# Decoder block on one core: new orders of the pipeline's stages, new shared PSUM banks, and two heads in the 32 rows of a values' product

**Profiler page.** One profiled execution on the slowest core, in us unless ns is written; L12 is line 12 of the kernel. 1 busy time (PEld: TensorE's weight loads), 2 busy tenths in 40 slices (PEclk: granted clock), 3 DMA queues, 4 the chain that ended last, 5 costly groups with the idle time before them and its releaser, 6 DMA issues.

```text
span 525.6 us, 13729 instructions
## 1 busy us (share of the span) xinstructions
PE 446.2 (85%) x4508; PEld 303.0 (58%) x4508; DVE 354.0 (67%) x1236; ACT 295.0 (56%) x951; POOL 201.1 (38%) x247
## 2 busy tenths in 40 slices
PE   4758999998979979979989988577899989989993
PEld 3324555655545535545555555356677777777783
DVE  4564667778758758757777675885566666656585
ACT  1126777878757758757777856641444544434430
POOL 8602030022153153152213325653255555555572
PEclk9969999999989999988999989769899999989998
DMA  7600001001010010020111012512322222221194
GB/s 199 161 12 14 32 3 52 10 32 38 19 67 23 18 67 23 19 68 17 34 58 34 18 44 81 175 47 62 78 83 80 76 79 81 77 78 57 44 345 132
DMA packets 41604, 34.69 MB, mean 66 GB/s; under 512 B 6464, under 2 KB 36432, under 8 KB 41536
## 3 DMA queue, kind: packets, MB, share of 16 engines
q1 hardware_dynamic: 36478, 24.51, 16.2%
q0 software_dynamic: 4320, 8.99, 5.1%
q10 hardware_dynamic: 738, 0.33, 0.2%
HBM read 17.26 MB, written 12.09 MB: 56 GB/s over the span
## 4 chain that ended last, share of the span: by engine, by line
PE 64%; DVE 14%; ACT 8%; issue 7%; another core or an unknown queue 4%; POOL 1%; DMA 0%; SPq 0%; ACTq 0%; DVEq 0%; POOLq 0%
PE ps_scores L855 7%; PE ps_shared L723 6%; PE ps_scores L677 6%; ACT probs L949 5%; PE ps_scores L706 5%; PE ps_shared L863 4%; PE ps_shared L872 4%; PE ps_scores L809 4%; PE ps_shared L660 3%; PE ps_scores L702 3%; PE ps_shared L773 2%; PE ps_scores L847 2%; PE ps_scores L711 2%; PE ps_scores L684 2%
## 5 line engine op out<-in xcount | busy, mean ns | idle before, releaser
L610 POOL DMA_INDIRECT ys<-ctx_t,xload x71 | 69.0, 972 | 66.7 <-ACT ctx_t L1044 50.3
L949 ACT ACTIVATE probs<-ps_scores 128x512 f32<-128x512 f32 x128 | 73.4, 612 | 14.8 <-PE ps_scores L711 14.8
L597 POOL TENSOR_TENSOR x1b<-x,bias 128x128 f32<-128x128 f32 x32 | 14.6, 456 | 159.7 <-DVE x L1178 159.6
L591 POOL DMA_INDIRECT xs<-xrow,posu x64 | 64.2, 1003 | 27.4 <-DVE rsum L1279 13.8
L855 PE MATMUL ps_scores<-wide,xe 128*128 x213 | 69.2, 435 | 1.1 <-DVE xe L1351 1.1
L945 ACT ACTIVATE s_copy<-ps_scores 128x512 f32<-128x512 f32 x64 | 37.5, 598 | 38.4 <-PE ps_scores L684 30.3
L1157 DVE TENSOR_REDUCE negmax<-ps_scores 128x4 f32<-128x512 f32 x64 | 42.8, 676 | 19.7 <-PE ps_scores L684 17.3
L1362 DVE COPY probs<-ps_shared 128x256 f32<-128x256 f32 x71 | 30.1, 424 | 33.9 <-PE ps_shared L863 19.2
L1034 ACT ACTIVATE xe<-ps_scores 128x128 fp32r<-128x128 f32 x71 | 19.8, 278 | 50.3 <-PE ps_scores L847 38.5
L872 PE MATMUL ps_shared<-wd,probs 128*128 x284 | 44.2, 279 | 0.1
L677 PE MATMUL ps_scores<-wide,qk 32*128 32x512 f32 x256 | 38.0, 664 | 6.7 <-ACT probs L949 4.4
(11 more groups left out here) (219 smaller groups left out, 1034.2 us busy)
## 6 DMA issues: line engine op xcount, KB each, us to landing
xload<-xs SPq DMA_DIRECT2D x71, 66.0 KB
wide<-qk SPq DMA_DIRECT2D x64, 64.0 KB, 1.9
wide<-ys SPq DMA_DIRECT2D x8, 512.0 KB, 8.6
ctx_t<-in_ctx SPq DMA_DIRECT2D x32, 64.0 KB, 2.0
out_x<-res SPq DMA_DIRECT2D x8, 256.0 KB, 3.1
ys<-ctx_t,xload POOLq DMA_INDIRECT x71
wd<-in_L_ffn_w_down SPq DMA_DIRECT2D x8, 128.0 KB, 3.4
xs<-xrow,posu POOLq DMA_INDIRECT x64
```

The source lines that it names most:

```text
L591: pool.indirect_dma_start(out=xs, out_offset=bass.IndirectOffsetOnAxis(ap=posu[:, g % 2, k, u:u + 1], axis=0), in_=xrow[:, g % 2, k, u, :] ...
L610: pool.indirect_dma_start(out=ys, out_offset=bass.IndirectOffsetOnAxis(ap=xload_i[:, i % XL, C + 1:C + 2], axis=0), in_=ybuf[:, i % 4, :], ...
L949: act.activation(probs[:, b % 2, j * HJ:(j + 1) * HJ, :].rearrange("p a t -> p (a t)"), SC[score_bank(("scores_t", b), j)][:], ACT.Exp)\
```

**Timings so far.**

| | before |
|---|---|
| time, median of 3 | 529.59 us (526.58 to 530.22) |
| the profiled execution: its time | 527.34 us |
| its span | 525.6 us |
| TensorE busy (matmuls) | 446.2 us (85%) |
| VectorE busy | 354.0 us (67%) |
| ScalarE busy | 295.0 us (56%) |
| GpSimd busy | 201.1 us (38%) |
| mean granted clock of TensorE | 0.942 of full speed |

**Computes.**

```python
qkv = x @ W_attn.T + b_attn
q, k, v = (to_heads(t) for t in jnp.split(qkv, 3, axis=-1))      # 16 heads of 8 channels
q, k = q * f, k * f
att = jnp.einsum('bhqd,bhkd->bhqk', q, k) * (1.0 / math.sqrt(HD))
att = jax.nn.softmax(jnp.where(causal, att, jnp.finfo(att.dtype).min), axis=-1)
y = jnp.einsum('bhqk,bhkd->bhqd', att, v)
y = y.transpose(0, 2, 1, 3).reshape(Bs, Ts, Cs) @ W_proj.T + b_proj
```

**Patch.** The lists of stages of SyncE, TensorE, ScalarE and VectorE have a new order, and the shared banks are dealt out anew. Two heads now share the 32 rows of a values' product: the values of a pair stand as [8 channels, one, 7 zeros | 16 zeros | 8 channels, one, 7 zeros], the first head of a pair multiplies with the first 32 columns of it and the second with the last 32, and both products are added up in the same 32 rows of PSUM. There are still 16 products of 128 columns for a sequence, but they fill 256 columns instead of 512: the copy to `yu` is half as wide, and two transposes take the place of four. VectorE waits for one semaphore more before the statistics of a group.

```diff
+VH = VW // 2
+VP = 3 * VH
...
     "PE": [
-        ("turn_max", -5, None, None),
-        ("scores", -4, None, None),
-        ("xout", -10, None, None),
-        ("turn_ffn", -11, None, None),
+        ("scores", -3, None, None),
+        ("turn_ffn", -10, None, None),
+        ("xscores", -8, None, None),
+        ("turn_y", -6, None, None),
+        ("values", -5, None, None),
+        ("xout", -9, None, None),
+        ("turn_x2", -7, None, None),
+        ("scores_t", -4, None, None),
+        ("router", -10, None, None),
+        ("attn_out", -6, None, None),
+        ("project_v", -1, None, None),
+        ("tall_sums", -5, None, None),
+        ("project", 0, 0, 0),
+        ("ranks", -14, None, 0),
+        ("gate_up", -42, None, None),
+        ("xproject", -7, None, None),
+        ("project", 0, 1, 0),
+        ("turn_x", 1, None, 0),
+        ("turn_max", -3, None, None),
+        ("turn_xprobs", -8, None, None),
+    ],
+    "ACT": [
         ("xscores", -9, None, None),
         ("turn_x2", -8, None, None),
-        ("turn_y", -7, None, None),
-        ("values", -6, None, None),
-        ("scores_t", -5, None, None),
-        ("project_v", -2, None, None),
-        ("router", -11, None, None),
-        ("attn_out", -7, None, None),
-        ("gate_up", -42, None, None),
-        ("tall_sums", -6, None, None),
-        ("turn_xprobs", -9, None, None),
-        ("ranks", -15, None, 0),
-        ("turn_x", 0, None, 0),
-        ("xproject", -8, None, None),
-        ("project", -1, 0, 0),
-        ("project", -1, 1, 0),
-    ],
-    "ACT": [
-        ("rstd_x", 2, None, 0),
-        ("turn_x2", -8, None, None),
-        ("route", -15, None, 0),
-        ("turn_y", -7, None, None),
-        ("values", -6, None, None),
-        ("xscores", -9, None, None),
         ("rstd_ffn", -10, None, None),
         ("exps", -5, 0, None),
+        ("exps", -5, 1, None),
         ("project_v", -2, None, None),
-        ("exps", -5, 1, None),
         ("exps", -5, 2, None),
-        ("turn_xprobs", -9, None, None),
         ("exps", -5, 3, None),
         ("turn_x", 0, None, 0),
+        ("rstd_x", 3, None, 0),
+        ("turn_max", -4, None, None),
+        ("xproject", -8, None, None),
+        ("split", -31, None, None),
         ("rstd_xattn", -7, None, None),
-        ("turn_max", -4, None, None),
-        ("split", -27, None, None),
-        ("weights", -39, None, None),
-        ("xproject", -8, None, None),
+        ("route", -14, None, 0),
+        ("weights", -42, None, None),
+        ("turn_xprobs", -9, None, None),
         ("copy", -3, 2, None),
         ("turn_ffn", -10, None, None),
+        ("turn_y", -6, None, None),
         ("copy", -3, 3, None),
+        ("values", -5, None, None),
     ],
     "DVE": [
+        ("split", -37, None, None),
+        ("row_max", 0, 1, None),
         ("xscores", -5, None, None),
-        ("weights", -36, None, None),
-        ("route", -11, None, 0),
+        ("xout", -6, None, None),
+        ("row_max", 0, 2, None),
         ("row_max", 0, 3, None),
+        ("turn_xprobs", -5, None, None),
         ("router", -7, None, None),
         ("attn_out", -3, None, None),
-        ("turn_xprobs", -5, None, None),
         ("tall_sums", -2, None, None),
+        ("norm_x_stats", 8, None, 0),
+        ("turn_x", 1, None, 0),
         ("norm_ffn", -6, None, None),
-        ("norm_x_stats", 8, None, 0),
+        ("route", -10, None, 0),
         ("ranks", -11, None, 0),
-        ("turn_x", 2, None, 0),
+        ("weights", -39, None, None),
         ("project", 3, 0, 0),
         ("project", 3, 1, 0),
         ("norm_xattn", -3, None, None),
         ("row_max", 1, 0, None),
-        ("xout", -5, None, None),
-        ("row_max", 1, 1, None),
-        ("split", -31, None, None),
-        ("row_max", 1, 2, None),
     ],
...
-BANK = {"turn_xprobs": 2, "turn_x": 3, "turn_y": 2, "xproject": 0, "attn_out": 3, "values": 3, "xscores": 1, "turn_ffn": 3, "xout": 2, "turn_max": 2, "project_v": 2, "tall_sums": 1, "router": 0, "turn_x2": 0, "ranks": 3, "project": (3, 1)}
+BANK = {"turn_xprobs": 1, "turn_x": 0, "turn_y": 0, "xproject": 3, "attn_out": 3, "values": 1, "xscores": 3, "turn_ffn": 2, "xout": 2, "turn_max": 2, "project_v": 0, "tall_sums": 1, "router": 2, "turn_x2": 0, "ranks": 0, "project": (2, 0)}
...
-        vst = sb("vst", [T, GB, NH, VW])
+        vst = sb("vst", [T, GB * NH * VW])
+        v_pairs = vst[:, 0:GB * NH // 2 * VP].rearrange("p (u a v) -> p u a v", u=GB, v=VP)
+        v_parts = vst[:, 0:GB * NH // 2 * VP].rearrange("p (a r s) -> p a r s", r=3, s=VH)
...
-        yu = sb("yu", [T, NJ * T])
+        yu = sb("yu", [T, 2 * T])
...
                 w.bank_read(("project_v", b))
-                for j in range(NJ):
-                    for i in range(HJ):
-                        h = j * HJ + i
-                        mm = pe.matmul(bank[VW * i:VW * (i + 1), j * T:(j + 1) * T], vst[:, b % 4, h, :],
-                                       probs[:, b % 2, h, :], start=True, stop=True, skip_group_check=True)
+                for r in range(2):
+                    for half in range(2):
+                        for i in range(4):
+                            pair = half * 4 + i
+                            mm = pe.matmul(bank[VW * i:VW * (i + 1), half * T:(half + 1) * T],
+                                           v_pairs[:, b % 4, pair, r * VH:r * VH + VW], probs[:, b % 2, 2 * pair + r, :],
+                                           start=(r == 0 and half == 0), stop=(r == 1 and half == 1), skip_group_check=True)
                 mm.then_inc(put_bank(("values", b)), 1)
 
             def tall_sums(b):
                 bank = w.bank_free(("tall_sums", b))
                 w.bank_read(("values", b))
-                for j in range(NJ):
-                    mm = pe.transpose(bank[:, j * T:(j + 1) * T], yu[:, j * T:(j + 1) * T], ident[:])
+                for half in range(2):
+                    mm = pe.transpose(bank[:, half * T:(half + 1) * T], yu[:, half * T:(half + 1) * T], ident[:])
...
-                act.activation(yu[:], bank[:], ACT.Copy).then_inc(drain, 1)
+                act.activation(yu[:], bank[:, 0:2 * T], ACT.Copy).then_inc(drain, 1)
...
-                heads = bank[:].rearrange("p (h v) -> p h v", v=VW)
+                heads = bank[:, 0:2 * T].rearrange("p (h v) -> p h v", v=VH)
```

More of the change, by code:

```diff
@@ L59 @@
     "SP": [
[L60 to L63, removed]
+        ("project", 14, 1, 0),
+        ("turn_x2", 10, None, None),
+        ("project", 16, 0, 0),
+        ("turn_max", 14, None, None),
     ],
@@ L310, in build @@
         ypair = x3T[:].rearrange("p (b c) -> p b c", b=B)
-        wgu_raw = [m[:, 0:4 * 2 * FF].rearrange("p (e f) -> p e f", e=4) for m in (vst[:].rearrange("p u h v -> p (u h v)"), flat)]
+        wgu_raw = [m[:, 0:4 * 2 * FF].rearrange("p (e f) -> p e f", e=4) for m in (vst[:], flat)]
         xload = sb("xload", [T, XL, RW])
@@ L318, in build @@
         yload = wide[:, 0:B * 2 * C].bitcast(fp32).rearrange("p (b r) -> p b r", b=B)
-        vflat = vst[:].rearrange("p u h v -> p (u h v)")
+        vflat = vst[:]
         xsilu = vflat[:, 0:768].rearrange("p (n f) -> p n f", n=3)
@@ L559, in _ @@
             const(pool.memset(vst[:], 0.0))
-            const(pool.memset(vst[:, :, :, HD:HD + 1], 1.0))
+            const(pool.memset(v_parts[:, :, 0:3:2, HD:HD + 1], 1.0))
             assert consts[0] == CONSTS + STORES
@@ L938, in project_v @@
                     act.wait_ge(const_ready, CONSTS + STORES)
-                act.activation(vst[:, b % 4, :, 0:HD], bank[:, 0:C].rearrange("p (h d) -> p h d", d=HD), ACT.Copy)\
+                act.activation(v_parts[:, b % 4 * NH // 2:(b % 4 + 1) * NH // 2, 0:3:2, 0:HD],
+                               bank[:, 0:C].rearrange("p (a r d) -> p a r d", r=2, d=HD), ACT.Copy)\
                     .then_inc(drain, 1)
@@ L1073, in group_stats @@
                     dve.wait_ge(x_in[1], 16)
+                w.ge(x_stats, g)
                 for u in range(GB):
```

**Estimate beforehand.** TensorE, together with the loop where scores' products wait for ScalarE's exponentials, was taken to bound the attention and routing pipeline. 529.6 - 3 - 10 - 3 = 513.6 us, raised to 517 us for closer waits; range 507 to 528 us.

**Effect.** Run time went down by 5.2%.

The kernel after takes 502.01 us (median of 4, 499.5 to 502.42) beside 529.23 us for the kernel before on the same chip: a ratio of 0.948, 95% interval 0.944 to 0.953. It saves 27 us where 12.6 us were forecast, and lies under the range.

What follows compares the result with a forecast made beforehand.

Steps and rivals of the forecast that it cites:

- the slots of the pipeline to be alike: Pipeline of attention and routing: some 36 slots of about 8.9 us.
- The wait of turn_y: TensorE, between scores and scores_t: half of 16.5 us in 27 slots saved, 0.3 us per slot, 10 us over 32.
- Two transposes of four: TensorE: 0.22 us per sequence removed, all gained only in the slot with projections, nothing under the exponentials; 3 us counted.
- The second projection's bank: TensorE: second projection no longer shares a bank with tall_sums, saving 0.46 us in one slot of four, 3 us.
- The depth of the pipeline: Stages of attention and routing: depth in slots stays the same, so filling and draining stay too.
- the experts behind: Experts behind the attention and routing pipeline: untouched by the change.
- The waits that were feared: Closer waits, turn_xprobs behind VectorE's read of tall_sums above all, lose some of the gain: 517 us, not 513.6.
- the way to the other side: TensorE waits for turn_ffn's copy and tall_sums' bank, 0.6 us per slot beyond savings: about 536 us; slower: chance 0.07.

**Why the prediction was wrong.**

The direction was right, the size was not: 12.6 us were forecast and 27 us measured. The step that failed was to take the slots of the pipeline to be alike. The largest single part of the gain, 10 to 13 us, is three long slots that had a cause of their own, and it was not in the forecast at all.

**The missing term, 10 to 13 us: scatters that stood around the masks.** The forecast took all slots to last about 8.9 us. They did not. Three of them lasted 12.80, 12.58 and 14.07 us beside 7.98 to 9.94 us for the others from 79.6 us on. In those three GpSimd issued four scatters of rows to the experts in a row just as TensorE did the causal masks of the scores. The completions of TensorE's products then reached ScalarE and VectorE up to 3.6 us late, TensorE stood for 3.3 us, and then its clock was at half for 3.4 to 6.8 us. The scatters stood there because GpSimd had waited 5.24 us for a small pair of ScalarE instructions (rstd_x) ahead of its 3.5 us of normalising. The change moves rstd_x forward in ScalarE's list; GpSimd's wait falls to 1.19 us, and two of the four scatters start 2.95 us into another slot, behind its masks:

```profile
169.44 1.04 POOL L531 TENSOR_TENSOR xn<-res,mv 128x512 f32<-128x512 f32 x1 [1.19 <-ACT rs L932]
...
173.11 1.01 POOL L595 DMA_INDIRECT xs<-xrow,posu  x1 [0.16 <-issue]
```

With that one entry moved in the kernel before, it fell from 530.85 to 520.82 us. With the scatters alone held back until the masks were complete, it fell from 528.43 to 515.2 us. With the entry alone moved back in the kernel after, that rose from 502.01 to 514.43 us. Issuing SyncE's placements of q and k a slot apart left the wait where it was. The moved scatters still cost a little: the slots of the kernel after in which they now lie last 8.11 to 8.14 us, and the same slots 7.72 us with the entry moved back.

**The wait of turn_y (the transpose of the attention's output) for the bank of xout (the cross-attention's output), counted as 10 us: mis-sized and misread.** The forecast divided 16.5 us of waits evenly over 27 slots and took half. But 3.3 us each in three long slots are 9.9 us of it, and there the bank was only where TensorE happened to stand. What is left is 6.6 us in 10 more waits. An ordinary slot of 7.98 us became 7.72 us in the kernel after where no scatter lay in it, 0.26 us and not 0.3, so the size was near there. Yet it can't be put down to turn_y's bank: moving xout alone behind the values' product, in the old banks, with the entries of ScalarE and VectorE that this needs, made the kernel 558.91 us instead of 528.43 us, and TensorE then waited for the copy of turn_ffn in the values' bank and ScalarE for xneg. The gain belongs to the whole new set of orders and banks.

**Two transposes of four, counted as 3 us: nothing in the old order, more in the new one, half of it by luck.** The forecast said that they lie under the exponentials and give 0.22 us only in the slots with projections. In the old order the pairs alone changed nothing that could be measured, 527.93 beside 528.43 us, and 0.04 to 0.07 us in such a slot. In the new order the kernel after without them took 508.66 us, 5 (by the ratios) to 7 us more. Of the 4.4 us by which its last scores start later, the slots with projections give 1.2 us, at 0.16 to 0.22 us each, so the mechanism of the forecast is right there. 2.2 us are luck: with the pairs a scatter no longer catches the end of xout's product. The remaining 1 us by the last scores and what comes behind them were not traced. It is tempting to say that the pairs are worth more because TensorE waits less for the exponentials ahead of the scores. That wait did shrink. From 80 to 300 us it was, before and then after:

```profile
PEld ps_scores L677 <- ACT probs L949: 4.8, 13, 0.4
```

```profile
PEld ps_scores L681 <- ACT probs L956: 0.4, 2, 0.2
```

But ordinary slots without a scatter last 7.72 us in the new order with and without the pairs, so the shorter wait did not make the transposes count there.

**The second projection's bank, counted as 3 us: can't be told apart.** Its wait of 0.5 us at most, 2.3 us in five weight loads from 90 to 330 us, is gone in the kernel after. But the slot with both projections fell by 0.30 us (9.14 to 8.84 us) where no scatter stood near and by 0.7 to 0.8 us where scatters stood (9.90, 9.91 and 9.94 to 9.14, 9.17 and 9.15 us), where this wait and the transposes together were counted as 0.68 us and the wait of turn_y as 0.3 us more. Without the pairs the first of these slots lasted 9.01 us. So all that the new orders and banks gave in it is 0.13 us, less than the 0.46 us of the term.

**What held.** The depth of the pipeline did not change, and the experts behind gave little: 23.2 of 25.1 us of the span are gained ahead of the last scores. The waits that were feared came as small ones. From 90 to 330 us TensorE's matmuls stood 1.8 us in all for turn_ffn's copy, ahead of xout, and 1.3 us for VectorE's read of tall_sums, ahead of turn_xprobs. The 536 us of the way to the other side are 517 us and 0.6 us in each of 32 slots; from 529.6 us the same 0.6 us would give 549 us.

The parts: 10 to 13 us for the early rstd_x and with it the three long slots, 5 to 7 us for the pairs within the new order, and the rest, 7 to 12 us, for the other orders and banks together, which no run took apart. They need not add up like this, as one depends on the other: in the new order the first slot with routing beside it lasted 8.22 us with rstd_x early and 9.09 us with it late, and in the old order 9.05 and 9.06 us.

**What to carry to other kernels.**

Before dividing a wait by the number of slots, look at its longest one and at the lengths of the slots: 16.5 us in 13 waits with 3.3 us as the longest are three events and a small remainder, and the three have a cause of their own. In a pipeline, see what GpSimd does when an unexplained ("remote") wait stands behind TensorE's work; moving a 0.5 us pair of instructions that GpSimd waits for can be worth more than the work that a change takes away. And price the work that is taken away in the schedule that the change makes: the same two transposes were worth nothing in one order and 5 to 7 us in the other, and 2.2 us of these were only a scatter that fell 0.17 us later in its slot.

**What the runs showed of the hardware.**

- Scatters of GpSimd (indirect DMAs of 128 rows, 0.97 to 1.0 us each) and late completions of TensorE's products go together. Without a scatter near, the four masks' semaphores come at 1.50, 1.56, 1.61 and 1.67 us behind the scores' start in slot after slot at full clock. With a scatter started 0.76 us in, the last three or all come at 2.2 to 2.5 us; with four around them, at up to 5.3 us. Holding the scatters back brought 1.50 to 1.67 us back. The moment counts: with rstd_x early in the kernel before, scatters that began 1.45 and 0.16 us ahead of the scores left the masks' semaphores at 1.50 to 1.67 us. The Trainium skill, "Trainium Architecture — The Big Picture", section "What this means for kernel authors", says that within the engine side of the on-chip memory only VectorE's and GpSimd's shared port pair contends. The runs here show another pair of engines in each other's way, TensorE's completions and GpSimd's indirect DMAs, but not that it has to do with this memory: whether it is the products or only their signals that are late, and through what, the trace doesn't tell. That the signals of four products came within 0.12 us, though the products started over 0.55 us, speaks for the signals.
- Plain DMAs issued by SyncE did not do this: in two slots of before, at 79.62 and 112.71 us, eight placements are issued from 1.1 us behind the scores' start on, and the semaphores come at 1.50 to 1.67 us. The Trainium skill, "DMA: Bandwidth & Descriptors", section "SWDGE vs HWDGE vs iDMA", says that GpSimd writes the descriptors of its DMAs itself and that DMAs issued by SyncE and ScalarE never touch that path. The runs agree in so far as only GpSimd's DMAs came with late completions.
- After each of the three long waits the granted clock of TensorE fell to 1.2 GHz, at once in two and 1.8 us later in one. By the Trainium skill, "TensorE: Matmul & The Clock Gate", section "What's actually happening", the clock depends on how busy TensorE has been; the trace agrees, the engine having stood 3.3 us before it fell. What it costs depends on the stretch: a long slot with 3.4 us at half clock lasted 12.58 and 12.80 us, one with 6.8 us lasted 14.07 us.
- A granted clock of 1.00 can also be a lack of records. Before 41 us the profile of the kernel before has 13.6 us at half clock and that of the kernel after none, but the latter's records of the clock begin only at 42.17 us. The matmuls of the scores tell the truth: from 30 to 40 us they take at least 1.05 us each in both kernels, and from 42 us on 0.59 us at the least. So both ran at half clock there, and the third scores start at 42.47 and 42.71 us. The mean granted clock of the kernel after, 0.965, is too high for this reason.
